# Attention's first and last units: order of loads, splits, gathers and score banks

## What was changed

SyncE issues the loads of heads 1 and 2 one unit later, behind the row of maxima of that unit. Four stored parts stand ahead of the first row in place of six, and on GpSimd five subtractions stand ahead of the first split in place of seven. The normalized outputs get four buffers in place of two. A one-column Exp is put ahead of ScalarE's first work. In the loop a store is issued ahead of a gather, and at the end the last two gathers ahead of the last two stores. The last 28 scores, those with no maxima beside them, go round seven PSUM banks (three of `ps_s`, four of `ps_m`) in place of three.

```diff
+        N_ON = 4
-        o_n = [sb(f"o_n{b}", [P // 2, SUB]) for b in range(2)]
+        o_n = [sb(f"o_n{b}", [P // 2, SUB]) for b in range(N_ON)]
+        warm = sb("warm", [P, 1])
...
-        BEFORE_ROW = 6
+        BEFORE_ROW = 4
...
+        ALONE, N_WIDE = (N_STEP - AHEAD) * CHUNK, 3 + CHUNK
+
         def score_bank(i):
-            return ps_s[:, i % 3, :]
+
+            k = i % 3 if i < ALONE else (i - ALONE) % N_WIDE
+            return ps_s[:, k, :] if k < 3 else ps_m[:, (k - 3) // 2, BANK * ((k - 3) % 2):BANK * ((k - 3) % 2 + 1)]
...
                 if u == 0:
                     for m in range(BEFORE_ROW, len(STORED)):
                         store_part(m)
+                if u == 1:
                     for b in range(CHUNK):
                         sp.wait_ge(part_stored[b], 16 * (len(STORED) // CHUNK))
-                if u < G - 1:
+                if 1 <= u < G:
                     for n in range(3):
-                        load(u + 1, n)
+                        load(u, n)
+                if u >= 6:
+                    store(u - 6)
                 if u >= 3:
                     gather(u - 3)
-                if u >= 6:
-                    store(u - 6)
...
-            store(N_UNIT - 6)
-            store(N_UNIT - 5)
             gather(N_UNIT - 3)
-            store(N_UNIT - 4)
+            for u in range(N_UNIT - 6, N_UNIT - 3):
+                store(u)
             store(N_UNIT - 3)
             gather(N_UNIT - 2)
+            gather(N_UNIT - 1)
             store(N_UNIT - 2)
-            gather(N_UNIT - 1)
             store(N_UNIT - 1)
...
-                if u >= 2:
-                    pool.wait_ge(o_stored[u % 2], 16 * (u // 2))
-                pool.tensor_tensor(o_n[u % 2][:, :], whole[0:P // 2, :], den[:, :], ALU.mult).then_inc(o_ready, 1)
+                if u >= N_ON:
+                    pool.wait_ge(o_stored[u % N_ON], 16 * (u // N_ON))
+                pool.tensor_tensor(o_n[u % N_ON][:, :], whole[0:P // 2, :], den[:, :], ALU.mult).then_inc(o_ready, 1)
...
+            act.activation(warm[:, :], pw.rows[:, 0:1], ACT.Exp)
             act.nop().then_inc(exp_done, FREE_SCORE)
...
-                pe.wait_ge(exp_done, at + 1)
+                if at < ALONE + 3:
+                    pe.wait_ge(exp_done, at + 1)
+                elif at < ALONE + N_WIDE:
+                    pe.wait_ge(max_done, FREE_MAX + 2 * N_STEP)
+                else:
+                    pe.wait_ge(exp_done, at - N_WIDE + FREE_SCORE + 1)
```

More of the change, by code:

```diff
@@ L1082, in attention @@
         o_ready = sem("o_ready")
-        o_stored = [sem(f"o_stored{b}") for b in range(2)]
+        o_stored = [sem(f"o_stored{b}") for b in range(N_ON)]
         h_T = pw.h_T
@@ L1167, in store @@
                 sp.wait_ge(o_ready, u + 1)
-                sp.dma_start(ho.o_T[HD * h:HD * (h + 1), BANK * c:BANK * (c + 1)], o_n[u % 2][:, :])\
-                  .then_inc(o_stored[u % 2], 16)
+                sp.dma_start(ho.o_T[HD * h:HD * (h + 1), BANK * c:BANK * (c + 1)], o_n[u % N_ON][:, :])\
+                  .then_inc(o_stored[u % N_ON], 16)
             for m in range(BEFORE_ROW):
@@ L1191, in _ @@
                     load(h + G, n)
-            store(N_UNIT - 6)
-            store(N_UNIT - 5)
             gather(N_UNIT - 3)
-            store(N_UNIT - 4)
+            for u in range(N_UNIT - 6, N_UNIT - 3):
+                store(u)
             store(N_UNIT - 3)
             gather(N_UNIT - 2)
+            gather(N_UNIT - 1)
             store(N_UNIT - 2)
-            gather(N_UNIT - 1)
             store(N_UNIT - 1)
-            for b in range(2):
-                sp.wait_ge(o_stored[b], 16 * (N_UNIT // 2))
+            for b in range(N_ON):
+                sp.wait_ge(o_stored[b], 16 * (N_UNIT // N_ON))
         @block.gpsimd
```

## The computation

```python
q = ((x @ wq + bq) * HEAD_DIM ** (-0.5)).reshape(b, s, N_HEADS, HEAD_DIM)
k = (x @ wk + bk).reshape(b, s, N_HEADS, HEAD_DIM)
v = (x @ wv + bv).reshape(b, s, N_HEADS, HEAD_DIM)
scores = jnp.einsum('bqhd,bkhd->bhqk', q, k)
p = jax.nn.softmax(scores, axis=-1)
o = jnp.einsum('bhqk,bkhd->bqhd', p, v).reshape(b, s, d)
```

## Baseline

| what | value |
|---|---|
| median of 3 runs | 1204.6 us (1204.3 to 1205.31) |
| the profiled execution, its own time | 1202.78 us |
| the profiled execution, span | 1201.0 us |
| granted TensorE clock, mean of the span | 0.957 |
| PE busy in the span | 1064.1 us (89%) |
| DVE busy in the span | 972.9 us (81%) |
| ACT busy in the span | 848.8 us (71%) |
| POOL busy in the span | 229.6 us (19%) |

### One profiled run, no edit

The page is one execution under the profiler, slowest core; times in us unless marked ns, Lnnn a source line. Parts: engine busy times, 40 slices in busy tenths (PEclk is TensorE's granted clock), DMA queues, the critical chain, the costliest instruction groups (busy, mean ns, idle before and its releaser), DMA issues. The chain is left out here.

```text
span 1201.0 us, 18126 instructions
## 1 busy us (share of the span) xinstructions
PE 1064.1 (89%) x6140; PEld 576.9 (48%) x6140; DVE 972.9 (81%) x1348; ACT 848.8 (71%) x1562; POOL 229.6 (19%) x504
## 2 busy tenths in 40 slices
PE   5889993686999999999999999999999568999994
PEld 2579892332333333333333333333333156777773
DVE  5876668565999999999999999999999076877767
ACT  4742521655888888888888888888888446888874
POOL 1500001154441111111111111111111125211100
PEclk9989997788999999999999999999999878999997
DMA  5131111131121112122112212211211110321101
GB/s 147 73 80 66 37 37 30 38 144 49 19 47 34 40 40 52 29 40 50 33 39 42 51 29 40 50 32 40 42 16 16 22 43 20 138 73 52 39 31 36
DMA packets 66012, 58.08 MB, mean 48 GB/s; under 512 B 48951, under 2 KB 59231, under 8 KB 62303
## 3 DMA queue, kind: packets, MB, share of 16 engines
q1 hardware_dynamic: 62668, 55.83, 18.6%
q10 hardware_dynamic: 3228, 1.18, 0.5%
q0 software_dynamic: 32, 0.00, 0.0%
HBM read 37.65 MB, written 5.31 MB: 36 GB/s over the span
## 5 line engine op out<-in xcount | busy, mean ns | idle before, releaser
L1345 DVE TENSOR_REDUCE at_maxes<-ps_m 128x1 f32<-128x1024 f32 x512 | 604.0, 1210 | 50.4 <-PE ps_m L1418 45.2
L1301 ACT ACTIVATE at_prob<-ps_s 128x512 f32<-128x512 f32 x1024 | 528.7, 604 | 117.5 <-PE ps_s L1403 117.3
L1418 PE MATMUL ps_m<-so_k,so_q 64*128 64x512 f32 x1024 | 409.5, 467 | 7.8 <-DVEq L1377 4.2
L1403 PE MATMUL ps_s<-so_q,so_k 64*128 64x512 f32 x1024 | 375.7, 446 | 30.9 <-ACT at_prob L1301 13.9
L1403 PEld LDWEIGHTS ps_s<-so_q,so_k 64*128 64x128 f32 x1024 | 170.1, 185 | 333.1 <-ACT at_prob L1301 305.6
L1434 PE MATMUL ps_o<-at_prob,so_v 128*32 128x512 f32 x2048 | 274.9, 609 | 0.0
L1418 PEld LDWEIGHTS ps_m<-so_k,so_q 64*128 64x128 f32 x1024 | 170.1, 185 | 52.5 <-DVE at_maxes L1345 32.5
L1790 ACT ACTIVATE ex_hid<-ps_h,ex_b_e 128x512 f32<-128x512 f32 x128 | 90.6, 708 | 32.4 <-PE ps_h L1968 29.9
L1226 POOL TENSOR_TENSOR so_neg_parts<-at_neg,at_zeros 128x4 fp32r<-128x4 f32 x64 | 12.9, 202 | 513.1 <-DVE at_neg L1351 513.0
L1791 ACT ACTIVATE ex_hid_hi<-ps_h,ex_b_e 128x512 fp32r<-128x512 f32 x128 | 91.3, 713 | 0.0
L1752 DVE TENSOR_TENSOR ex_hid_lo<-ex_hid,ex_hid_hi 128x512 fp32r<-128x512 f32 x112 | 84.3, 794 | 0.0
(11 more groups left out here) (295 smaller groups left out, 1192.1 us busy)
## 6 DMA issues: line engine op xcount, KB each, us to landing
at_groups<-at_o_out SPq DMA_DIRECT2D x256, 32.0 KB, 2.1
ex_gate_b<-scr_gate SPq DMA_DIRECT2D x8, 1024.0 KB, 4.7
so_k<-scr_k SPq DMA_DIRECT2D x30, 256.0 KB
so_q<-scr_q SPq DMA_DIRECT2D x60, 128.0 KB
ew_w<-in_L_ffn_w_dram SPq DMA_DIRECT2D x16, 256.0 KB, 3.2
so_q<-at_neg_T SPq DMA_DIRECT2D x256, 1.0 KB
hy_m_fwd<-in_c_fwd_dram SPq DMA_DIRECT2D x1, 2112.0 KB, 8.1
hy_m_inv_i<-in_c_inv_dram SPq DMA_DIRECT2D x1, 2112.0 KB, 8.3
```

What stands on the lines that cost most here:

```text
L1301: act.activation(prob[n % 3][:, BANK * j:BANK * (j + 1)], score_bank(n * CHUNK + j), ACT.Exp)\
L1345: dve.tensor_reduce(maxes[:, t % NT, half:half + 1], ps_m[:, half, :], AX.X, ALU.max).then_inc(max_done, 1)
L1403: pe.matmul(score_bank(at), k_op[b][0:TILE_ROWS, P * k:P * (k + 1)], q_op[b][0:TILE_ROWS, BANK * c:BANK * (c + 1)], start=True, stop=True)\
L1418: ins = pe.matmul(ps_m[:, c // 2, BANK * (c % 2):BANK * (c % 2 + 1)], q_op[h % G][rows, P * i:P * (i + 1)], k_op[h % G][rows, BANK * c:BAN ...
```

## Expected

VectorE's maxima were taken to set the pace in the long middle, unchanged; savings at attention's start and end, 4.5 + 0.8 + 6.5 + 2 + 3.2 = 17 us, gave 1187.6 us, range 1181 to 1195.

## On the chip

Faster: a run takes 1.4% less time than it did.

The changed kernel takes 1188.26 us (median of 4 runs, 1187.08 to 1188.77), against 1204.95 us before (4 runs, 1204.3 to 1205.72): a ratio of 0.986, with a 95% interval of 0.9843 to 0.9877. Its profiled execution took 1187.84 us, with a span of 1186.0 us and a mean granted clock of 0.962.

The account below looks back on a forecast made before the run.

Parts of the forecast that it names:

- The first split: Start of attention: an earlier split removes VectorE's and TensorE's pause and about 1.5 us of slowed products, about 4.5 us saved.
- The table load: Start of attention: the 1.28 us Exp table load moves to where ScalarE is idle, about 0.8 us saved.
- The row of maxima behind the head loads: Second unit's row, issued before head 1's loads: 9.27 us wait goes, 3 us returns at later rows, net 6.5 us.
- The end: Last seven steps: seven banks leave TensorE's 2.2 us a step setting the pace, 2 us saved; earlier last gather, 3.2 us.
- The middle: Long middle of attention: VectorE's maxima set the pace unchanged; more output buffers and the new store order worth nothing.

## Looking back

### Why the prediction came out right, with one term too high and one too low

The prediction was 1187.6 us, and 1188.26 were measured. The main cause of the 15 us between the two profiles is that three stretches at the two ends of attention got shorter: that up to the first scores, with the wait for the first split, by 4.98 us; that with the waits for rows of maxima behind head loads by 4.51 us; and the chain after the last row by 6.36 us (3.08 and 3.28). The table load gave 0.73 us. Together they are 16.58 us, where the prediction had 17. The long middle stayed nearly as it was.

**The first split.** The prediction took 4.5 us off: VectorE and TensorE no longer wait for a split behind two more subtractions, and the products behind the pause aren't slowed. The first score came 4.98 us sooner after the stage ahead, and with the two subtractions and the two stores put back alone it came 4.95 us later again, with the pause of 3.15 us back, and the kernel took 1193.01 us. The 128-wide products ran in 1.16 us, against 2.08 before and 2.07 with this part put back. Right.

**The table load.** The prediction took 0.8 us off; from the first score product to the first exponential it is 0.73 us less. Right in that stretch, though no run takes the table load away alone. It would have been worth nothing with the old order of the loads, where the second row's arrival set the pace and the table load only filled waiting time: with that order put back alone, and the table still loaded early, the first score to the sixth row took 61.16 us, as before the change (61.08 us).

**The row of maxima behind the head loads: the step with the wrong size.** The prediction took off the second unit's wait of 9.27 us and let 3 us of it come back at the third and fourth row, a net 6.5 (9.27 less 3 is 6.27). The mechanism held: the second row no longer waits, and the third and fourth do. But 6.74 and 0.94 us came back, and the stretch that holds these waits, from the first exponential to the sixth row, became only 4.51 us shorter.

The waits alone would give still less, 2.31 us: they were 9.27 us and 0.72 us (for the third row) before, and 7.68 us after. The other 2.2 us are about what TensorE lost ahead of its wait in the kernel before. There its granted clock was 0.59 from 265 to 272 us, and it did 31 products in 7 us (first line). The changed kernel did 34 in 5 us at 1.00 (second line), a pace at which 31 take an estimated 4.6 us:

```profile
265.00:272.00 7.00, 6.88 (x31) 1.81 (x28) 4.24 (x5) 3.13 (x7) 6.77 (x5) 0.59 0.33 94
```

```profile
265.00:270.00 5.00, 4.90 (x34) 1.85 (x32) 4.46 (x6) 4.17 (x9) 4.23 (x5) 1.00 0.44 111
```

The slow products filled part of the time until the row came, so that the 9.27 us were less than the whole of it: with the old order of the loads put back alone, TensorE ran at 1.00 until it had to wait, and the same wait took 12.38 us. That kernel took 1194.29 us.

What comes back could have been estimated: in the trace of before the second row came 19.20 us after the loads in front of it began to be issued, and in the changed kernel the third came 19.28 us after. The loads begin to be issued at 263.32 us there, so 19.20 us later is 282.5 us, while the product that needs the row was ready at 275.86 (282.60 less the wait of 6.74).

What makes it 19 us was not in the prediction, which spoke only of about 30 us of transfer for two heads. The runs show that the k loads keep few DMA engines busy: in a run that issued the q loads behind the row, with the k loads alone in front of it, 0.12 of the 16 engines were busy, at 41 to 51 GB/s. Each is one DMA that repeats 16 rows twice. With each issued as two DMAs of 16 rows, no row waited and the kernel took 1179.71 us, which is 8.55 us below the changed kernel's median. The Trainium skill, page "DMA: Bandwidth & Descriptors", section "Rules for kernel authors", says that an outermost dimension of c repeats confines a whole DMA to at most c engines; here c is 2, and two of 16 is 0.125: the trace agrees with 0.12. The section "Why a DMA increments its semaphore by 16 and not by 1" adds that a DMA on k engines uses the lowest-numbered ones; by that rule the rows, whose destination also has two as its outermost size, stand behind the k loads on the same two engines. No run here shows which engines a DMA ran on.

**The end.** The prediction took 2 us off for the seven banks and 3.2 us for the last gather. ScalarE's last output came 3.08 us sooner after the last row, and the next stage began 3.28 us sooner after that. The banks are worth a little more than predicted, but not for another reason: TensorE's own work set the pace, as foreseen, 15.02 us busy of 15.08, which is 2.15 us for each of the last seven steps. The prediction's own figures gave more than its 2 us: ScalarE's exponentials of two of these steps began 2.61 us apart before (938.88 less 936.27), and seven steps at 2.2 us save 2.9. But the two don't add up as the prediction had it: with the old order of gathers and stores put back alone, the end took 29.80 us from the last turn of maxima to the next stage, against 24.48 us with both parts and 30.84 us with neither; with three banks put back alone it took 27.54. So one part brought 1.04 us (the banks) or 3.30 us (the new order) without the other, but 6.36 us came with both. The four output buffers and the loop's new order of stores stayed in all these runs, so their share, if any, is in each of the three numbers and was not tried. The two parts meet in one chain: in the old order each gather stands behind the store of the unit before it, 6.73 us a unit, and outputs that are ready sooner only wait.

**The middle.** The prediction expected nothing there. From the sixth to the last row it took 0.96 us longer; the profile has one wait of 1.2 us for a row of maxima near 455 us, which the profile of before has not:

```profile
445.43 0.65 SPq L1137 DMA_DIRECT2D so_k<-scr_k  x1
448.55 2.65 SPq L1162 DMA_DIRECT2D so_q<-at_neg_T  x4
```

That row was issued 3.12 us behind a k load, where two rows shortly before it stand 4.50 and 4.58 us behind theirs. None of the six experiments shows such a wait, and what moved this k load was not tried. Since the term for the rows was 2 us too high and that for the end about 1 us too low, and the stage ahead of attention ended 1.41 us later in this profile while the rest ended 0.79 us sooner, the total came out near the prediction partly by offset.

### What to carry to other kernels

When a small transfer that the next product needs is queued behind large ones, moving it in front only passes the wait on to the next small one: take the time from the issue of the large loads to the landing behind them in the trace of before (19.2 us here), and set it against the time at which the next one is needed. Then look at the share of DMA engines while those loads run; here a share of an eighth went with loads whose access pattern, and not their bytes, was the cost. At the end of a stage, two improvements on the same chain (the producer's last output and the order in which it is fetched) have to be priced together.

### What was not expected of the hardware

With two more subtractions and two more stores put back ahead of the first split, the granted clock fell to 0.51, which is the lower of the two levels, for the stretch from 264 to 269 us, though TensorE had been busy for 3.83 of the 5 us ahead of it at 1.00; the changed kernel, with 3.85 of 5 us busy in its stretch from 255 to 260 us, kept 1.00 behind it. The kernel before, which has the late split too, shows such a stretch as well, 0.59 from 265 to 272 us. With the split put back neither cost nor gain came of it: the row that is needed next came 26.69 us after the first score, against 26.80 in the changed kernel, later than the slow stretch in both.
